# Who makes the masked key copies: VectorE, or VectorE and GpSimd

### What is the reference?

```python
def _attn(q, k, v):
    q = q.reshape(q.shape[0], q.shape[1], H, HD).transpose(0, 2, 1, 3)
    k = k.reshape(k.shape[0], k.shape[1], H, HD).transpose(0, 2, 1, 3)
    v = v.reshape(v.shape[0], v.shape[1], H, HD).transpose(0, 2, 1, 3)
    scores = jnp.einsum('bhnd,bhmd->bhnm', q, k) * HD ** (-0.5)
    p = jax.nn.softmax(scores, axis=-1)
    o = jnp.einsum('bhnm,bhmd->bhnd', p, v)
    return o.transpose(0, 2, 1, 3).reshape(o.shape[0], o.shape[2], D)
...
h = _ln(x, ln1_w, ln1_b) * (1 + sc1[:, None, :]) + sh1[:, None, :]
qkv = h @ Wqkv + bqkv
q, k, v = jnp.split(qkv, 3, axis=-1)
x = x + _attn(q, k, v) @ Wos + bos
h = _ln(x, ln2_w, ln2_b) * (1 + sc2[:, None, :]) + sh2[:, None, :]
x = x + _attn(h @ Wq + bq, context @ Wk + bk, context @ Wv + bv) @ Woc + boc
h = _ln(x, ln3_w, ln3_b) * (1 + sc3[:, None, :]) + sh3[:, None, :]
x = x + jax.nn.gelu(h @ W1 + b1, approximate=False) @ W2 + b2
```

### What was edited?

The copies of heads 0 to 3 stay on VectorE, with a semaphore of their own. Those of heads 4 to 15 are made by GpSimd, at the head of step s in its own program, ahead of the chunk which that step may host.

```diff
+KEYS_ON_DVE = 4
...
                 if not st.big:
                     if first % st.hpt == 0:
                         wait_taken(pe, st, ("qt", first // st.hpt))
-                    pe.wait_ge(keys_placed, st.key0 + first + st.heads)
+                    if first < KEYS_ON_DVE:
+                        pe.wait_ge(keys_placed_dve, st.key0 * KEYS_ON_DVE + first + st.heads)
+                    else:
+                        pe.wait_ge(keys_placed, st.key0 * (H - KEYS_ON_DVE) + first + st.heads - KEYS_ON_DVE)
...
-            def place_keys(st, first, n):
-                for h in range(first, min(first + n, H)):
-                    if st.kind == "self" and h % st.hpt == 0:
-                        wait_taken(dve, st, ("kt", h // st.hpt))
-                    elif h == 0:
-                        wait_taken(dve, st, ("kc", 0))
+            def place_keys(st):
+
+                wait_taken(dve, st, ("kt", 0) if st.kind == "self" else ("kc", 0))
+                for h in range(KEYS_ON_DVE):
                     tile = key_tile[:, :, h // st.hpt, 0:st.width]
                     nc.vector.tensor_scalar(key_store(st)[:, h, :, 0:st.width], tile, col("mask", h % st.hpt), None,
-                                            ALU.mult).then_inc(keys_placed, 1)
+                                            ALU.mult).then_inc(keys_placed_dve, 1)
...
-                    if not st.big and s < st.units:
-                        place_keys(st, 4 + s * st.heads, st.heads)
...
+            def place_keys(st, first, n):
+
+                for h in range(first, min(first + n, H)):
+                    if st.kind == "cross" and h == KEYS_ON_DVE:
+                        wait_taken(pool, st, ("kc", 0))
+                    elif st.kind == "self" and h in (KEYS_ON_DVE, st.hpt):
+                        wait_taken(pool, st, ("kt", h // st.hpt))
+                    tile = key_tile[:, :, h // st.hpt, 0:st.width]
+                    nc.gpsimd.tensor_scalar(key_store(st)[:, h, :, 0:st.width], tile, col("mask", h % st.hpt), None,
+                                            ALU.mult).then_inc(keys_placed, 1)
...
+                        if s < st.units and not st.big:
+                            place_keys(st, KEYS_ON_DVE + s * st.heads, st.heads)
                         if s < st.units:
                             for c in parts[s]:
                                 work_on(c)
```

More of the change, by code:

```diff
@@ L206, in plan_stages @@
             pair0 += H // 2
-            key0 += 0 if st.big else H
+            key0 += 0 if st.big else 1
     return stages, products, places, split, rotated
@@ L424, in build @@
         queries_turned, keys_turned = sem("queries_turned"), sem("keys_turned")
-        keys_placed = sem("keys_placed")
+        keys_placed, keys_placed_dve = sem("keys_placed"), sem("keys_placed_dve")
         max_made = sem("max_made")
@@ L1202, in project @@
                     if not st.big and what == ("kt", 0):
-                        place_keys(st, 0, 4)
+                        place_keys(st)
                 elif name in ("q", "k", "kc", "ctx"):
```

### What does the profiler show before the change?

One profiled execution on the slowest core, in us unless ns is written; L12 is line 12 of the kernel. 1 busy time (PEld: TensorE's weight loads), 2 busy tenths in 40 slices (PEclk: granted clock), 3 DMA queues, 4 the chain that ended last, 5 costly groups with the idle time before them and its releaser, 6 DMA issues.

```text
span 481.4 us, 10070 instructions; the slowest of 8 cores (475.4 to 481.4 us)
## 1 busy us (share of the span) xinstructions
PE 371.8 (77%) x3868; PEld 287.1 (60%) x3868; DVE 332.4 (69%) x760; ACT 282.9 (59%) x658; POOL 183.1 (38%) x118
## 2 busy tenths in 40 slices
PE   2688799768696599997859797676769777777866
PEld 1445466645585467775749686565456566664645
DVE  3757977857875457777687467899586359985843
ACT  1536678524827389993464547755282847863834
POOL 1737667312904539781530232560130330701010
PEclk9879989989889899999778899799785999897999
DMA  7944455310330507760210305400120213000000
GB/s 164 270 150 131 133 143 164 100 56 1 95 125 7 180 13 219 223 204 15 57 45 1 121 1 168 152 1 1 25 75 1 99 13 132 1 3 0 3 1 23
DMA packets 13479, 39.90 MB, mean 83 GB/s; under 512 B 1483, under 2 KB 4472, under 8 KB 13432
## 3 DMA queue, kind: packets, MB, share of 16 engines
q1 hardware_dynamic: 13432, 39.25, 27.4%
HBM read 38.99 MB, written 0.26 MB: 82 GB/s over the span
## 4 chain that ended last, share of the span: by engine, by line
PE 40%; DVE 32%; ACT 19%; issue 4%; DMA 2%; POOL 2%; SPq 0%; DVEq 0%; ACTq 0%; POOLq 0%
PE bank L564 11%; PE bank L566 10%; PE bank L565 10%; ACT probs L1024 6%; DVE turned L1100 5%; DVE neg_max L1261 5%; PE bank L816 3%; DVE keys L1148 3%; PE bank L731 2%; ACT turned L1032 2%; DVE mod_raw L1303 2%; DMA vec<-in_vectors 2%; ACT tall L1013 2%; ACT ff_w L928 2%; ACT bank L1013 2%
## 5 line engine op out<-in xcount | busy, mean ns | idle before, releaser
L1024 ACT ACTIVATE probs<-bank,neg_max 128x256 f32<-128x256 f32 (+1 forms) x256 | 85.2, 418 | 48.0 <-DVE neg_max L1261 47.3
L1261 DVE TENSOR_REDUCE neg_max<-bank 128x2 f32<-128x512 f32 (+1 forms) x96 | 58.8, 614 | 25.1 <-PE bank L566 24.1
L1100 DVE TENSOR_TENSOR turned<-bank,turned 128x512 f16<-128x512 f32 (+1 forms) x96 | 64.9, 676 | 14.6 <-ACT turned L1032 13.9
L816 PE MATMUL bank<-ident,probs 128*128 128x128 f32 (+1 forms) x384 | 65.0, 299 | 5.4 <-DVE turned L1100 3.4
L1494 POOL TENSOR_TENSOR rstd<-var_eps,minus_half 128x2 f32<-128x2 f32 (+1 forms) x15 | 9.7, 646 | 147.2 <-DVE var_eps L1117 147.2
L1032 ACT CAST turned<-bank 128x512 f16<-128x512 f32 (+1 forms) x96 | 57.1, 607 | 8.1 <-PE bank L816 8.1
L1472 POOL TENSOR_TENSOR self_w<-staging,self_w 128x1024 f16<-128x1024 f32 x18 | 39.0, 2167 | 47.5 <-ACT self_w L928 47.0
L816 PEld LDWEIGHTS bank<-ident,probs 128*128 128x128 f32 (+1 forms) x384 | 47.8, 158 | 13.3 <-issue 10.5
L1472 POOL TENSOR_TENSOR cross_w<-staging,cross_w 128x1024 f16<-128x1024 f32 (+1 forms) x21 | 43.8, 2085 | 29.3 <-ACT cross_w L928 28.6
L1472 POOL TENSOR_TENSOR ff_w<-staging,ff_w 128x1024 f16<-128x1024 f32 x18 | 38.4, 2132 | 32.4 <-ACT ff_w L928 31.9
L938 ACT ACTIVATE hidden<-bank,shift,gain 128x128 f32<-128x128 f32 x24 | 10.9, 455 | 66.0 <-PE bank L666 65.8
(11 more groups left out here) (196 smaller groups left out, 1248.0 us busy)
## 6 DMA issues: line engine op xcount, KB each, us to landing
staging<-in_w SPq DMA_DIRECT2D x58, 512.0 KB, 4.6
staging<-in_mod_w SPq DMA_DIRECT2D x11, 512.0 KB, 4.3
rows<-in_out_b SPq DMA_DIRECT2D x12, 128.0 KB, 4.5
x<-in_x SPq DMA_DIRECT2D x1, 256.0 KB, 2.9
staging<-in_w SPq DMA_DIRECT2D x1, 256.0 KB, 5.9
out_dram<-x SPq DMA_DIRECT2D x2, 128.0 KB, 1.7
cond<-in_cond SPq DMA_DIRECT2D x1, 128.0 KB, 3.9
cos_t<-in_cos_t SPq DMA_DIRECT2D x1, 128.0 KB, 7.7
```

Source lines behind the costliest of these rows:

```text
L816: last = nc.tensor.transpose(g[0:n, i * N + qt * P:i * N + (qt + 1) * P], probs[:, ring, at:at + n], ident[:])
L1024: last = nc.scalar.activation(probs[:, ring, r * w:(r + 1) * w], bank(st, ("scores", u))[:, r * w:(r + 1) * w], ACT.Exp, bias=neg_max[:, m ...
L1100: return nc.vector.tensor_tensor(o, src, high, ALU.subtract)
L1261: nc.vector.tensor_reduce(neg_max[:, (st.unit0 + u) % 4, 0:rows_n], s, AXX, ALU.max, negate=True)\
```

### How fast was the old version?

| | |
|---|---|
| Time, median of 3 runs | 483.47 us (481.66 to 489.67) |
| The profiled execution's own time | 483.21 us |
| Its span on the slowest core (core 0) | 481.4 us |
| Spans of the 8 cores | 475.4 to 481.4 us |
| Busy: TensorE, VectorE, ScalarE, GpSimd | 371.8, 332.4, 282.9, 183.1 us |
| Shares of the chain that ended last: TensorE, VectorE, ScalarE, GpSimd | 40%, 32%, 19%, 2% |
| Share of the masked copies (L1148) in that chain | 3% |

### What happened to the run time?

The kernel now needs 3.7% more time.

The changed kernel took 499.86 us (median of 4 runs, 498.72 to 503.09). Runs of the kernel before, taken with it, had a median of 486.57 us. The ratio is 1.0369, with a 95% interval of 1.0276 to 1.0462: slower, where the forecast was 4 us faster. Two of the four runs of the kernel before were over 1.5% above its fastest and are left out of the ratio, though not of the median; by the ratio the loss is 499.86 x (1 - 1 / 1.0369) = 17.8 us.

The account below looks back on a forecast made before the run. VectorE was taken to set the pace in the third layer's self attention, busy 34.39 of 37 us. Terms: 4 + 2 + 1.5 - 2 - 1.3 = 4.2 us saved, giving 479 us, range 470 to 486.

Parts of the forecast that it names:

- freeing it of 22 us of copies: Moving 24 of 32 copies of each kind off VectorE; credited 4 and 2 us in self attentions, 1.5 in fourth-layer cross attention.
- 1.7 more in the third layer's cross attention: Third layer's cross attention: 1.7 of the 3 us delay come back because VectorE no longer stands still there.
- the 1.5 us credited to the fourth layer's cross attention: Fourth layer's cross attention, where GpSimd has no weights to split, was to get 1.5 us faster.
- A GpSimd self copy costs about 1 us: Estimated 1 us for a self copy, from GpSimd's 2.13 us for 1,024 columns.
- VectorE's four copies standing still at the start: Both self attentions: GpSimd's copy begins while VectorE makes heads 0 to 3, which stand still; about 1 us lost in each.
- its strongest way to a slower kernel: GpSimd copies well over 1 us; its in-order queue holds TensorE in chunk-hosting steps: 490 us; slower by over 2%, chance 0.07.
- heads 6 and 7 queue behind a chunk: Third layer's cross attention: their scores and the first unit's turn wait behind a weight subtraction, moving 3 us later.
- the net 1.3 us of the prediction's sum: Third layer's cross attention: loss charged in the sum, a 3 us delay of which 1.7 come back.

### Why was the prediction wrong?

The forecast was 479 us (470 to 486) and the time 499.86 us, 3.7% above the kernel before. The main cause: GpSimd works through its program in order, and the change put each unit's copies between the weight chunks of the stage's steps, so that a copy stood behind a chunk of 2.13 us and behind the chunk's own wait for ScalarE. TensorE waited 8.5, 7.8 and 5.0 us for GpSimd's copies in the three attention stages of the small layers (the third and fourth) that have chunks (core 0, as all stages below). With the same twelve copies of 1.56 us made ahead of a stage's chunks, and no work taken from any engine, these waits were gone and the kernel took 479.39 us, 0.9927 of the time before (0.9888 to 0.9966). That kernel also makes VectorE's sums over three modulation chunks four steps later; this alone left the waits as they were and took 499.47 us. TensorE's clock is not the main cause: in those three stages TensorE was busy 98.5 us after the change and 97.6 before, and only the slowest core lost more to it, with the fourth layer's self attention at 51.37 instead of 49.18 us.

Step by step:

- *VectorE is the limit of the third layer's self attention, and freeing it of 22 us of copies is worth some 7.5 us, with 1.7 more in the third layer's cross attention.* Right in sum, and there partly by luck, as errors of both signs cancel. With those copies made by nobody, the five stages from the third layer's self attention to the fourth's cross attention came to 164.03 instead of 173.15 us, 9.1 less, where 9.2 was credited. The two self attentions gave 5.7 and 3.2 us (credited: 4 and 2), the third layer's cross attention 1.1 (1.7); the 1.5 us credited to the fourth layer's cross attention did not show, its stretch took 26.37 us at a mean granted clock of 0.84, between TensorE's two levels of 1.2 and 2.4 GHz, against 25.50 us at 0.96 before.
- *A GpSimd self copy costs about 1 us.* Too low: it costs 1,564 ns in the median. The estimate scaled the price of a subtraction, 2.13 us for 1,024 columns, to 512. This was the smaller error: with GpSimd copying only two thirds of the columns, at 1,135 ns, the five stages still summed to 177.86 us, 4.7 more than before, where the changed kernel had 185.26, and TensorE still waited 4.6, 7.0 and 2.9 us for copies.
- *What GpSimd gives back in the two self attentions is 1 us each, from VectorE's four copies standing still at the start.* This is the step that failed. The standing still was there and was sized well: VectorE's eight remaining self copies, 546 ns on average and 340 at the shortest, stood still for 1.6 us in all. But it was the only price charged to those stages. The queue behind the chunks, which the prediction worked out for the cross attention, holds in the self attentions too, and there it was left out. Against the kernel in which nobody makes those copies they took 10.3 us more (57.66 against 47.37) and 6.7 us more (49.18 against 42.46), where 2 us in all was charged; at the 1,135 ns of the shortened copies, near the predicted price, still 4.8 and 4.1 us more. That GpSimd had been busy 15.59 of 37 us beforehand looked like room; with eleven of the twelve copies among seven chunks it ran from 296.82 to 330.07 almost without a gap, 5.4 us for two heads and one chunk. The prediction did name this as its strongest way to a slower kernel, at 490 us, and gave slower by over 2% a chance of 0.07.
- *In the third layer's cross attention heads 6 and 7 queue behind a chunk and the scores move by 3 us.* Right in mechanism, too small in size: one wait of 5.7 us for those copies, and the stage grew from 29.61 to 32.81 us, by 3.2 instead of the net 1.3 us of the prediction's sum, to 4.3 above the kernel without those copies. The turn of the first unit came 4.7 us later in the stage than before (12.62 us after its start against 7.91), not 3. The chunk began no later, 7.87 us after the stage's start against 8.06, each time after GpSimd had waited for ScalarE. But the chunk ended at 355.33 and TensorE went on at 357.21, 1.9 us later, where the prediction had 0.7: the two copies behind it took 0.65 us each and began 0.49 us after it. With only 128 of the chunk's columns subtracted, a wait of 4.0 us was left, so the wait for ScalarE weighs more in it than the subtraction.

On VectorE's standing still: the Trainium skill, "SBUF — State Buffer", section "Who interferes with whom", says that VectorE in its two-port modes and GpSimd take one shared pair of SBUF ports by an exclusive lock, held for the whole instruction. The trace before agrees: a copy that elsewhere lasts 0.34 us took 1.98 us and ended 0.14 us after the subtraction of GpSimd that it met. The trace after agrees less: in the third layer's self attention VectorE's four copies began 0.06 us ahead of one copy of GpSimd, which lasted 1.73 us, and all four were done after 1.94 us; in the whole trace VectorE's self copies lasted 341 to 781 ns, so none waited out a whole copy of GpSimd, and here the measurement decides. Either way the loss does not hang on it: with GpSimd's copies made first, VectorE's copies lasted as long and the time was back.

### What carries over to other kernels?

Before work moves to an engine with time to spare, write out that engine's program step by step: what stands ahead of the moved piece, what that waits for, and when the consumer wants the piece. GpSimd was busy 15.59 of 37 us in the third layer's self attention before the change and was still late with what was moved to it. Put pieces that a tight consumer awaits ahead of bulk work that nobody needs soon; here that order was worth some 20 us, between 499.86 and 479.39 us.

### What did the runs show of the hardware?

GpSimd's multiplication of one 16-bit tensor by a mask column is dearer per column than its subtraction of two tensors. The copies took 1,564 ns at 512 columns and 1,135 ns at 340: (1,564 - 1,135) / 172 = 2.5 ns a column. The subtraction took 2.13 us for 1,024 columns and, where only 128 were subtracted, 0.43 us: (2.13 - 0.43) / 896 = 1.9 ns a column. VectorE's shortest copy of 512 columns took 337 ns, less than a quarter of GpSimd's. The Trainium skill, "GPSIMD Engine Reference", section "3.1 Elementwise — side-by-side cycle accounting", gives about 2.6 cycles an element for a `tensor_tensor` of two inputs, by an estimate 2.2 ns at its 1.2 GHz, a little above the 1.9 ns measured here. For a tight unrolled loop it gives 769 ns for 512 elements as the best case; these copies take twice that.

With all copies made ahead of the chunks, the third layer's feed-forward took 22.81 us, against 19.28 us before, with the same 130 matmuls: its mean granted clock was 0.78 instead of 1.00, and TensorE was busy 17.41 instead of 13.08 us. ScalarE and VectorE were as busy there as before. The cross attention ahead of it ran at 0.92 instead of 0.75, with TensorE busy 18.75 instead of 22.54 us, and was 3.2 us shorter. The two stages together took 49.23 us, against 48.89 before: the spell of low clock only lay in another stage. What decides where it falls was not tried.
